# Moments of three layer norms by summing activations on ScalarE, constant biases, and a leaky step with its bias in one VectorE instruction

**Trace summary.** One profiled execution on the slowest core, in us unless ns is written; L12 is line 12 of the kernel. 1 busy time (PEld: TensorE's weight loads), 2 busy tenths in 40 slices (PEclk: granted clock), 3 DMA queues, 4 the chain that ended last, 5 costly groups with the idle time before them and its releaser, 6 DMA issues. The chain is left out here.

```text
span 1806.6 us, 24068 instructions
## 1 busy us (share of the span) xinstructions
PE 1530.5 (85%) x6298; PEld 984.2 (54%) x6299; DVE 1262.0 (70%) x2108; ACT 932.9 (52%) x1712; POOL 1230.1 (68%) x726
## 2 busy tenths in 40 slices
PE   4576898888888888899799798671799999999997
PEld 2132444434444444344254254341699999999996
DVE  2499999899899899899899899613233333333332
ACT  2565676676676685675675775321233333333332
POOL 0387878789789789788888879624355555555553
PEclk9598899899899899899899899775899999999998
DMA  3400500500600600600600500321832332232222
GB/s 119 199 0 1 222 0 18 217 24 1 233 21 3 235 12 12 234 6 18 234 6 18 213 15 18 141 103 59 249 60 52 55 57 54 52 57 54 55 52 36
DMA packets 62778, 145.37 MB, mean 80 GB/s; under 512 B 11526, under 2 KB 43680, under 8 KB 54392
## 3 DMA queue, kind: packets, MB, share of 16 engines
q1 hardware_dynamic: 42600, 108.20, 16.3%
q0 software_dynamic: 20112, 36.46, 9.5%
HBM read 121.85 MB, written 23.84 MB: 81 GB/s over the span
## 5 line engine op out<-in xcount | busy, mean ns | idle before, releaser
L542 POOL TENSOR_TENSOR bx<-u,wide 128x1024 f32<-128x1024 f32 x256 | 599.8, 2357 | 34.3 <-DVE ss L1149 28.6
L1149 DVE TENSOR_TENSOR_SCAN ss<-ss,bx 128x512 f32<-128x512 f32 x416 | 507.5, 1220 | 36.6 <-ACT ss L754 24.4
L754 ACT ACTIVATE ss<-dt,zero_bias,a_neg 128x512 f32<-128x512 f32 x512 | 392.3, 777 | 264.3 <-DVE hc L1163 252.4
L929 PE MATMUL ysum<-hc,ident 128*128 128x512 f32 x832 | 434.6, 646 | 82.1 <-DVE hc L1163 55.5
L1406 ACT ACTIVATE hidden<-up,b 128x128 f32<-128x128 f32 x568 | 177.4, 363 | 374.3 <-PE up L1432 374.3
L929 PEld LDWEIGHTS ysum<-hc,ident 128*128 128x128 f32 x832 | 155.6, 202 | 289.1 <-issue 149.6
L1375 POOL DMA_INDIRECT out<-result,tokens x71 | 163.1, 2297 | 199.7 <-DVE result L1496 188.7
L1163 DVE TENSOR_TENSOR hc<-ss,wide 128x512 f32<-128x512 f32 x416 | 284.1, 683 | 9.3
L1432 PEld LDWEIGHTS up<-rows_t,w 128*128 128x128 f32 x2272 | 266.6, 193 | 4.6 <-DVE tokens L1473 1.0
L1432 PE MATMUL up<-rows_t,w 128*128 128x128 f32 x2272 | 267.1, 276 | 0.6 <-DVE tokens L1473 0.6
L1446 PE MATMUL down<-w_all,hidden 128*128 x1136 | 256.9, 379 | 0.0
(11 more groups left out here) (159 smaller groups left out, 1773.6 us busy)
## 6 DMA issues: line engine op xcount, KB each, us to landing
wide<-bc SPq DMA_DIRECT2D x64, 1024.0 KB, 7.0
rows<-region POOLq DMA_DIRECT2D x71, 129.0 KB, 3.5
wide<-in_w SPq DMA_DIRECT2D x8, 1024.0 KB, 12.7
w_all<-in_w SPq DMA_DIRECT2D x8, 1024.0 KB, 6.5
f<-in_x SPq DMA_DIRECT2D x8, 512.0 KB, 8.5
x<-in_x SPq DMA_DIRECT2D x8, 512.0 KB, 3.5
mod_row<-mod_rows SPq DMA_DIRECT2D x8, 512.0 KB, 4.3
out<-x SPq DMA_DIRECT2D x8, 512.0 KB, 9.2
```

What stands on the lines that cost most here:

```text
L542: nc.gpsimd.tensor_tensor(bx[:, q % NBX, :, :], u[:, j, :].unsqueeze(1).to_broadcast([P, 2, L]), b_bc[:, st:st + 2, :], ALU.mult).then_inc ...
L754: nc.scalar.activation(ss[k % NSS][:, :], dt[:, j, :], ACT.Exp, scale=a_neg[:, j, st:st + 1], bias=zero_bias[:, 0:1]).then_inc(exp_done, 1)
L929: nc.tensor.matmul(ysum[:, :], ident[:, :], state, start=(st == 0), stop=(st == DS - 1)).then_inc(y_summed, 1)
L1149: nc.vector.tensor_tensor_scan(state, bank, bx[:, (k // 2) % NBX, k % 2, :], 0.0, ALU.mult, ALU.add).then_inc(scan_done, 1)
```

**Old kernel.**

| what | before |
|---|---|
| median of 3 runs | 1806.9 us (1802.17 to 1808.54) |
| the profiled execution's own time | 1808.66 us |
| its span | 1806.6 us |
| TensorE matmul busy | 1530.5 us (85%) |
| VectorE busy | 1262.0 us (70%) |
| GpSimd busy | 1230.1 us (68%) |
| ScalarE busy | 932.9 us (52%) |
| mean granted TensorE clock | 0.908 of full speed |

**Computes.**

```python
h = _layernorm(x, axis=-1) * (1 + ca) + sa                  # norm "x"
# _L0_attn_ref(h, ...):
h = _mamba(x, ...)                                          # 512 channels x 16 states, a recurrence over 512 tokens
h = _ln(h + x, ln1_w, ln1_b)                                # norm "1"
f = jnp.einsum('bld,ed->ble', h, ffn_w1) + ffn_b1
f = jnp.where(f >= 0, f, SLOPE * f)                         # the leaky step
f = jnp.einsum('ble,de->bld', f, ffn_w2) + ffn_b2
return _ln(f + h, ln2_w, ln2_b)                             # norm "2"
...
x = x + ga * _L0_attn_ref(h, ...)
h = _layernorm(x, axis=-1) * (1 + cb) + sb                  # norm "3"
x = x + gb * _L0_ffn_ref(h, ...)                            # top 2 of 8 experts for each token

def _ln(x, w, b):
    m = x.mean(-1, keepdims=True)
    v = ((x - m) ** 2).mean(-1, keepdims=True)
    return (x - m) * jax.lax.rsqrt(v + EPS) * w + b
```

**Change tried.** Norms 1, 2 and 3 no longer take their moments from VectorE's batch-norm instructions. ScalarE sums each row in an identity activation with an accumulated output, turns the sums into negated means, sums the squares of the differences in a second pass, and takes the root from that; the negated means also replace the step that negated the root. Norm "x" keeps the batch-norm instructions. The leaky step's biased copy, which ScalarE wrote back to PSUM, is gone: VectorE adds the bias and takes the maximum in one instruction. Biases that were tiles of zeros, ones and epsilons become constants, in every ScalarE activation that used them, the decay among them. Many steps of all engines get other places in the tables.

```diff
+SUMMED = NORMS[1:]
...
             def offset(which):
                 def step(s):
-                    wait_apart(pool, less_ready[which], s + 1, pool_set)
-                    nc.gpsimd.tensor_tensor(shift[which][:, :], mv[which][:, :, 0], less[which][:, :],
-                                            ALU.mult).then_inc(shift_ready[which], 1)
+                    if which in SUMMED:
+                        wait_apart(pool, root_ready[which], s + 1, pool_set)
+                        mean, root = less_mean[which][:, :], rstd[which][:, :]
+                    else:
+                        wait_apart(pool, less_ready[which], s + 1, pool_set)
+                        mean, root = mv[which][:, :, 0], less[which][:, :]
+                    nc.gpsimd.tensor_tensor(shift[which][:, :], mean, root, ALU.mult).then_inc(shift_ready[which], 1)
                 return step
 
...
@@ -659,13 +670,13 @@
                 def step(s):
                     act.wait_ge(abs_ready, JT * s + j + 1)
                     nc.scalar.activation(dt[:, j, :], dt[:, j, :], ACT.Exp, scale=-1.0,
-                                         bias=zero_bias[:, 0:1]).then_inc(a_own, 1)
+                                         bias=0.0).then_inc(a_own, 1)
                 return step
 
...
-                                         bias=f1_slope_b[:, j:j + 1])
-                    nc.scalar.activation(bp[j % 2][:, :], bp[j % 2][:, :], ACT.Identity,
-                                         bias=f1_b[:, j:j + 1]).then_inc(f1_copied, 1)
+                                         bias=f1_slope_b[:, j:j + 1]).then_inc(f1_copied, 1)
                 return step
 
...
+            def sums(which, before, src):
+
+                def part(q):
+                    def step(s):
+                        before(q, s)
+                        ins = nc.scalar.activation(norm[:, q, :], src(q), ACT.Identity, bias=0.0,
+                                                   accum_out=total[which][:, q:q + 1])
+                        if q == TT - 1:
+                            ins.then_inc(total_ready[which], 1)
+                    return step
+
+                def mean(s):
+                    act.wait_ge(total_ready[which], s + 1)
+                    nc.scalar.activation(less_mean[which][:, :], total[which][:, :], ACT.Identity, scale=-1.0 / DM,
+                                         bias=0.0).then_inc(mean_ready[which], 1)
+                return [part(q) for q in range(TT)] + [mean]
+
+            def squares(which, src):
+
+                def part(q):
+                    def step(s):
+                        if q == 0:
+                            act.wait_ge(mean_ready[which], s + 1)
+                        ins = nc.scalar.activation(norm[:, q, :], src(q), ACT.Square, bias=less_mean[which][:, q:q + 1],
+                                                   accum_out=spread_sum[which][:, q:q + 1])
+                        if q == TT - 1:
+                            ins.then_inc(squares_ready[which], 1)
+                    return step
+                return [part(q) for q in range(TT)]
...
                 def step(s):
-                    act.wait_ge(mean_ready[which], s + 1)
-                    nc.scalar.activation(log_var[which][:, :], mv[which][:, :, 1], ACT.Ln,
-                                         bias=eps[:, 0:1]).then_inc(log_var_ready[which], 1)
+                    if which in SUMMED:
+                        act.wait_ge(squares_ready[which], s + 1)
+                        spread, scale = spread_sum[which][:, :], 1.0 / DM
+                    else:
+                        act.wait_ge(mean_ready[which], s + 1)
+                        spread, scale = mv[which][:, :, 1], 1.0
+                    nc.scalar.activation(log_var[which][:, :], spread, ACT.Ln, scale=scale,
+                                         bias=eps).then_inc(log_var_ready[which], 1)
                     act.wait_ge(log_var_ready[which], s + 1)
                     nc.scalar.activation(rstd[which][:, :], log_var[which][:, :], ACT.Exp, scale=-0.5,
-                                         bias=zero_bias[:, 0:1]).then_inc(root_ready[which], 1)
+                                         bias=0.0).then_inc(root_ready[which], 1)
+                    if which in SUMMED:
+                        return
                     act.wait_ge(root_ready[which], s + 1)
                     nc.scalar.activation(less[which][:, :], rstd[which][:, :], ACT.Identity, scale=-1.0,
-                                         bias=zero_bias[:, 0:1]).then_inc(less_ready[which], 1)
+                                         bias=0.0).then_inc(less_ready[which], 1)
                 return step
...
+            def norm1_free(q, s):
+                if q == 0:
+                    wait(act, h3_ready, s)
+                act.wait_ge(out_full, 2 * s + q // 2 + 1)
+
+            def norm2_free(q, s):
+                act.wait_ge(f2_full, 2 * s + q // 2 + 1)
+
+            def norm3_free(q, s):
+                act.wait_ge(x1_ready, s + 1)
+
+            def rows_of_x1(q):
+                return x1[:, q, :]
+
+            sum1, square1 = sums("1", norm1_free, half), squares("1", half)
+            sum2, square2 = sums("2", norm2_free, half), squares("2", half)
+            sum3, square3 = sums("3", norm3_free, rows_of_x1), squares("3", rows_of_x1)
...
-                    front={13: [next_modulation], 21: [root("x", eps_out)], 24: [nx[0]], 26: [nx[1], nx[2], nx[3]], 30: [hidden(0), hidden(1)],
-                           32: [tap(0)], 33: [tap(1)], 45: [tap(2)], 50: [tap(3)], 51: [silu_x], 55: [copy_xdbl], 59: [dt_abs(0), dt_relu(0)],
-                           60: [dt_exp(0)], 61: [dt_log(0), dt_abs(1), dt_relu(1), dt_exp(1), dt_log(1)]},
-                    gates={4: [dt_abs(2)], 5: [dt_relu(2), dt_exp(2), dt_log(2)], 6: [dt_abs(3)], 9: [dt_relu(3)], 10: [dt_exp(3), dt_log(3)],
-                           15: [copy_z(0)], 18: [skip(0)], 19: [skip(1), skip(2)], 20: [copy_z(1)], 21: [copy_res(0), copy_res(1)], 25: [skip(3)],
-                           26: [copy_z(2)], 27: [copy_z(3)], 51: [silu_z]},
-                    back={18: [root("1", eps_in)], 19: [n1[0], n1[1], n1[2]], 21: [n1[3]], 25: [hidden2(0), hidden2(1)], 30: [copy_f1(0)],
-                          32: [copy_f1(1)], 34: [copy_f1(2)], 38: [copy_f1(3)], 49: [root("2", eps_in)], 50: [n2[0], n2[1], n2[2], n2[3]],
-                          56: [root("3", eps_out)], 58: [n3[0]], 59: [n3[1], n3[2]], 60: [n3[3]]},
-                    tail={2: [copy_h3(0)], 3: [copy_h3(1)]},
+                    front={17: [next_modulation], 21: [root("x", LN_EPS_OUT)], 25: [nx[0], nx[1]], 29: [nx[2], nx[3], hidden(0)], 35: [hidden(1)],
+                           36: [tap(0)], 38: [tap(1)], 48: [tap(2)], 51: [tap(3)], 52: [silu_x], 57: [copy_xdbl], 58: [dt_abs(0), dt_relu(0)],
+                           62: [dt_exp(0), dt_log(0)], 63: [dt_abs(1), dt_relu(1), dt_exp(1), dt_log(1)]},
+                    gates={4: [dt_abs(2)], 6: [dt_relu(2), dt_exp(2), dt_log(2), dt_abs(3), dt_relu(3), dt_exp(3), dt_log(3)], 10: [copy_z(0)],
+                           17: [skip(0)], 18: [skip(1), skip(2), copy_z(1), copy_res(0)], 25: [copy_res(1), skip(3), copy_z(2)], 28: [copy_z(3)],
+                           52: [silu_z]},
+                    back={10: [sum1[0]], 13: [sum1[1]], 15: [sum1[2], sum1[3], sum1[4]], 16: [square1[0], square1[1]],
+                          17: [square1[2], square1[3], root("1", LN_EPS_IN)], 19: [n1[0], n1[1], n1[2]], 21: [n1[3]], 24: [hidden2(0), hidden2(1)],
+                          33: [copy_f1(0)], 34: [copy_f1(1)], 38: [copy_f1(2), copy_f1(3)], 42: [sum2[0]], 44: [sum2[1]],
+                          47: [sum2[2], sum2[3], sum2[4]], 48: [square2[0], square2[1], square2[2], square2[3]], 49: [root("2", LN_EPS_IN), n2[0]],
+                          51: [n2[1], n2[2], n2[3]], 54: [sum3[0], sum3[1], sum3[2], sum3[3]], 55: [sum3[4], square3[0], square3[1]],
+                          56: [square3[2], square3[3]], 57: [root("3", LN_EPS_OUT)], 59: [n3[0], n3[1], n3[2]], 60: [n3[3]]},
+                    tail={3: [copy_h3(0), copy_h3(1)]},
...
                     nc.vector.tensor_tensor(yg[:, j, :], yg[:, j, :], ysum[:, :], ALU.add).then_inc(y_read, 1)
                 return step
 
-            def half(q):
-                return bp[q // 2][:, (q % 2) * DM:(q % 2 + 1) * DM]
-
-            def before_norm1(half, s):
-                dve.wait_ge(out_full, 2 * s + half + 1)
-                wait(dve, h3_ready, s)
-
-            norm1 = moments("1", before_norm1, half)
-
             def leaky(j):
                 def step(s):
                     dve.wait_ge(f1_copied, JT * s + j + 1)
-                    nc.vector.tensor_tensor(f1[:, j, :], f1[:, j, :], bp[j % 2][:, :], ALU.max).then_inc(f1_ready, 1)
-                return step
-
-            norm2 = moments("2", lambda half, s: dve.wait_ge(f2_full, 2 * s + half + 1), half)
```

(64 more changed lines are left out.)

3 lines of the change are left out of this document (1 added, 2 removed).

**Outcome.** The kernel now needs 1.3% more time.

The changed kernel takes 1829.7 us (median of 4 runs, 1823.3 to 1833.2) against 1806.3 us before (4 runs): a ratio of 1.0131, with a 95% interval from 1.0103 to 1.0159. It is slower by 23 us, where 1784 us had been forecast. The profiled execution took 1833.2 us, its span is 1831.6 us.

The account below looks back on a forecast made before the run. The prediction took VectorE to bound the kernel while a sequence is scanned: 1806.9 us, less 39 for removed rows, plus 2 for the leaky step, 9 for new waits and 5 for the last back, gives 1784 us, between 1768 and 1805.

Parts of the forecast that it names:

- VectorE limits the rounds: While a sequence is scanned, VectorE is the limit, busy 150.99 of 160 us; VectorE time removed should shorten a round.
- 39 us leave the limiting engine, less 2 us for the leaky step: Batch-norm rows removed beside scans in seven of eight backs save VectorE 39 us; the costlier leaky step takes back 2.
- ScalarE gains 13.3 us a sequence and loses 2.6: 24 added passes cost 13.3 us, dropped biased copies save 2.6; ScalarE's round goes from 103 to about 114 us.
- New waits of 1 to 1.5 us a round: VectorE waits for ScalarE and GpSimd, from late decays in a round's last quarter, take back some 9 us overall.
- The last back loses 5 us: With no scan beside it, two ScalarE passes lengthen each norm by about 2.5 us, less biased copies: about 5 lost.
- The strongest way to the slow side: Sums waiting in ScalarE's order and costly accumulations delay decays some 6 us in seven rounds, near 1815 us; slower: 0.11.

**Why the prediction was wrong.**

The prediction was 1784 us, between 1768 and 1805; measured are 1829.7 us. The step that failed is one that the sum does not have: it added up the changed computation and put the moved places of the steps at nothing. With all three parts of the computation at the places of the kernel before, the kernel took 1788.1 us; with the places moved as in the change it took 1829.7 us. The moved places cost 42 us, and that is the main cause of the slower time. That 1788.1 lies so near to 1784 is in part luck: the saving was put too high and the loss of the last back did not come.

A round is the scan of one sequence, 64 units, from VectorE's first scan instruction to that of the next sequence, and its turn is the passage to the next round. The old places are those in the tables of the kernel before. The profiled executions of the three kernels, by the part of a round and summed over all eight rounds, counted from the starts of VectorE's scans:

| us | computation at old places, less before | changed kernel, less computation at old places |
|---|---|---|
| units 0 to 11 | -3.4 | +28.8 |
| units 12 to 61 | -17.7 | -1.3 |
| units 62, 63 and the gap to the next round | +4.9 | +13.8 |
| sum | -16.2 | +41.3 |

Step by step:

- VectorE limits the rounds: right for the kernel before, where it stood idle for 8.0 of the 139.3 us of a round (mean of the fourth to seventh). In the changed kernel it stood idle for 15.0 of 145.0 us.
- "39 us leave the limiting engine, less 2 us for the leaky step": the rows went, but occupied time fell by 3.9 us a round at the old places (131.3 to 127.4), at this rate 27 us in seven rounds instead of 37. The nine units of a round that had held the rows, 5.6 us of them, got 2.4 us shorter. Units with one row of batch-norm statistics of 0.40 us took 2.04 us, the same units without it take 1.86. One of them before, and the same unit at the old places:

```profile
641.68 1.22 DVE L1149 TENSOR_TENSOR_SCAN ss<-ss,bx 128x512 f32<-128x512 f32 x1
642.80 0.40 DVE L1000 BATCH_NORM_STATS2 stats<-bp 128x6 f32<-128x256 f32 x1
643.13 0.67 DVE L1163 TENSOR_TENSOR hc<-ss,wide 128x512 f32<-128x512 f32 x1
643.72 1.22 DVE L1149 TENSOR_TENSOR_SCAN ss<-ss,bx 128x512 f32<-128x512 f32 x1
```

```profile
631.58 1.22 DVE L1205 TENSOR_TENSOR_SCAN ss<-ss,bx 128x512 f32<-128x512 f32 x1
632.84 0.69 DVE L1219 TENSOR_TENSOR hc<-ss,wide 128x512 f32<-128x512 f32 x1
633.45 1.22 DVE L1205 TENSOR_TENSOR_SCAN ss<-ss,bx 128x512 f32<-128x512 f32 x1
```

  The row starts 0.10 us before the scan's end, where the product, which needs the scan's result, starts 0.04 us after it; so the row puts the product off by 0.19 us and not by 0.40.

- ScalarE gains 13.3 us a sequence and loses 2.6: the passes and readouts are 14.9 us at the old places (81.7 and 37.2 us over eight sequences), but the constants took 45 us off the 512 decays, which the prediction left out. ScalarE's busy time is 930.2 us in the changed kernel, against 932.9 before. The 103 us of a round to which the prediction added were those of a stretch of 160 us; a round of 139.3 us has about 90 of them (103.18 x 139.3 / 160, an estimate), so ScalarE had more room than was counted.
- New waits of 1 to 1.5 us a round: 2.0 us at the old places (idle 8.0 to 10.0), and 7.0 us in the changed kernel. The 5.0 us between the two come with the moved places, which had no term: this is the failed step. The prediction looked for waits where ScalarE has the new sums, in the last quarter of a round; they came at the start and the turn of a round, where the tables had been rearranged.
- The last back loses 5 us: it did not. From the last scan to the first expert product it took 121.3 us before, 120.8 in the change, 116.5 at the old places. Each norm did get longer there, by 1.3 to 1.5 us instead of 2.5 (from the moments of the third of its four groups of rows to the first normalization 2.6 us before, 3.9 to 4.1 in the change). What made up for it lies elsewhere, in part in TensorE's clock: of the four groups of eight products that end the feed-forward net, two took 3.7 to 3.8 us before and one 3.6 in the change, the others 1.99 us; the granted clock around them was 0.78 before and 0.91 in the change. The constants alone left the stretch at 121.1 us.
- The strongest way to the slow side, late decays through the sums, came nearest in time (1815 us) and was wrong in its cause: with the sums alone the kernel takes 1797.1 us, against 1805.4 for the kernel before beside it.

What the moved places do, as the traces show it. First, the order of TensorE at the start of a round: the step-size product is ahead of the transposes and the gate product right behind them, while ScalarE waits in order for these transposes and makes no decays. VectorE's waits in units 0 to 7 rise from 3.3 us a round at the old places to 6.5. TensorE's pause before it is longer too, 6.67 us against 5.20, and the clock behind it stays at half for 23.9 us on end, against 6.8 and 10.2 us with a stretch at full clock between. With only the new places of front and gates (the next sequence up to its step sizes, the gate of this one) added to the old ones, which put the step-size product ahead of the transposes, the kernel took 1847.8 us and units 2 to 5 were 30.4 us longer in sum; with only those of the tail (choice of experts) added, which put the gate product right behind the transposes, they were 4.4 us longer. Second, the integer conversions moved to where a GpSimd product starts beside them; the second of the two took 2.33 us instead of 0.16 in six rounds, 13 us. With only the tail's new places added, where both conversions and the two products ahead of them met GpSimd instructions, the kernel took 1830.4 us: these rows were 36.4 us longer and the units where they stand 36.7, so that such waits count in full. Third, the turn: the step sizes of the next sequence are placed later and VectorE's waits for them are 5.4 us longer in sum than at the old places. The gaps ahead of a round's first scan are 3.5 us longer in sum (21.0 against 17.5), and that is VectorE's branch at the end of a loop pass: at the three turns that have it the gaps are 5.0 to 5.2 us against 3.4 to 4.0, in all these kernels the time from the branch to the next instruction less 0.3 us. The rest of the 13.8 us is for the most part an addition that moved into unit 62 from unit 60, which got shorter. These parts are read from the traces; no run took them away one by one.

Fewer moved places do the same: with only those of ScalarE's back (copies, roots, normalizations) moved and everything else at the old places, sums included, the kernel took 1829.3 us against 1788.1. ScalarE then stands 15.5 us in sum ahead of the normalizations of norm 3, for a GpSimd product, against 2.5, and the branch takes 5.2 to 5.7 us against 3.7 to 4.3. The costs of the parts do not add up to that of the whole set.

The Trainium skill, page "SBUF — State Buffer", sections "SBUF: two separate sides" and "Who interferes with whom", says that VectorE and GpSimd share a pair of ports which is locked for a whole instruction, and names VectorE instructions with two inputs in SBUF, and those in its two-port modes (copies and casts can be), among those that take it. This case agrees: the second conversion (2.33 us) and, with the tail's new places alone, both conversions and the products of two SBUF tiles (up to 2.40 us) wait until the GpSimd instruction beside them ends, an addition of two SBUF operands put in the conversion's place waits as long, while the product of a PSUM bank with an SBUF tile takes 0.69 us with GpSimd beside it or without.

**What to carry to other kernels.**

Where every engine has a fixed order, a new set of places is a change of its own: cost it apart from the computation, by asking of each moved step which engine stands still behind it, above all where one round turns into the next. A row of the limiting engine is worth its duration only if the engine had other work to do then; one that stands between an instruction and a successor that has to wait for it was worth less than half here. When a mix of two schedules is used as an experiment, it brings waits of its own; put the changed computation on the unchanged schedule instead.

**What the runs showed of the hardware.**

- A per-partition bias costs ScalarE about 90 ns an instruction: the decay took 777 ns with a tile of zeros as its bias and 686 ns with a constant, and steps of four columns 297 and 205 ns. The Trainium skill, page "ScalarE: Activation LUTs", section "What ACT_TABLE_LOAD costs", gives about 93 ns for each such operand; the trace agrees.
- An accumulated output adds an instruction to ScalarE that reads the sum, 186 to 199 ns each.
- VectorE's branch back at the end of a loop pass costs microseconds: from branch to next instruction it took 2.9 to 3.1 us before, 3.7 to 4.3 with the computation at the old places, 5.3 to 5.5 in the change. The fetch of 8 KB of instructions is seen to start 1.0 to 1.3 us after the branch before and 3.4 to 3.5 us after it in the change, both with 1 MB broadcasts under way; with none under way, with the front's places alone put back, it started at 0.9 to 1.2 us. So a broadcast under way is not enough to delay it, and why it starts later in the change stays open. Three of the branches lie in the loop, so this is some 7 us of the change's time against the kernel before, and 4 us against the old places; it was not taken away by itself in any run.
